# Graph attention on one core: one value product in the middle of every slot, preparation pieces at its end, and the mask's comparison on ScalarE

## The chip, the cores and the metric

The kernel runs on one core of a Trainium2 chip. The metric is device time in microseconds (us), the median of several executions; lower is better. Five engines work side by side: TensorE (PE in the profile, its weight loads PEld), VectorE (DVE), ScalarE (ACT), GpSimd (POOL) and SyncE (SP, which here only issues transfers). Each runs its own list of instructions in order; semaphores order them against each other.

## What is computed

Four layers, each added to its own input: graph attention with a feed-forward block, a mixture of experts, a relational graph layer, and another mixture of experts. Only the first stage, the attention of the first layer, is touched by the change. There are 16 graphs of 512 nodes with 128 features, 8 heads of 16, and a 512x512 matrix of integers per graph:

```python
x = layernorm(x)
allowed = (adj > 0) | (adj.T > 0) | eye
q, k, v = split(x @ Wqkv.T + bqkv)                 # per head
scores = where(allowed, (q / 4) @ k.T, -inf)
ctx = softmax(scores) @ v
```

The rest of the first layer, the experts and the relational layer follow in later stages, on what this stage leaves in memory: the normalised rows, the transposed adjacency, the products ctx, and the expert weights split into two parts of less precision, which GpSimd prepares during the attention.

## The kernel before

All of the stage is in `attend` (from L214). A unit is one graph and 4 of its heads, so there are 32 units, 16 graphs times 2. Each engine runs its own copy of one loop: over `it` from -5 to 31, and inside it over 4 slots `kt` from 0 to 3. In iteration `it` the kernel works on up to four things at once.

*Unit it, by key.* For each slot and each of 4 heads TensorE computes a 128x512 tile of scores with keys on the partitions (`by_key`, L642) into one of 4 PSUM banks `s2`, adds the mask to it by two matmuls of an identity with the mask (`masked_first` L647, `masked_rest` L653), and ScalarE takes the exponential (`exps`, L468). `values` (L663) then multiplies the exponentials of one slot with the values: 4 calls, each recorded as two matmuls, on 32 columns of the array each.

*Unit it+2, by query.* For the row maxima TensorE computes the scores once more with queries on the partitions (`by_query`, L632), 4 tiles per slot, and VectorE adds the mask and takes the maximum of each (`maximum`, L554). These tiles go through 3 PSUM banks `s1`, in a rotation written out in `rotation` (L197) which also hands a bank to one preparation piece per slot. With 3 banks and 5 uses in a slot, tile 0 of a slot takes the bank of tile 2 of the slot before, tile 1 that of tile 3, tile 2 that of the preparation piece, and tile 3 that of tile 0 of its own slot.

*Preparation.* Graph b is prepared in iterations 2b-5 and 2b-4. In the first (`first_of`), after slots 1 and 2 the adjacency is transposed on TensorE (`adj_turned`, L677; ScalarE copies it out, L487), and after slot 3 the normalised x (`x_turned`, L685). In the second (`second_of`) the projections follow (`project` L692, twice, and `project_v` L698); ScalarE takes the high part (`high`, L509) and VectorE the low part (`low`, L573) and the values (`values_in`, L580). After slot 0 stands `maxima_turned` (L669), which turns the finished maxima; ScalarE negates them (L480).

*Units it+3 and it+1.* SyncE brings in the parts of q and k (`load_unit`, L324) and the negated maxima (`shift`, L333).

GpSimd has its own list, one round per graph: `norm(b)` (L404 to L418, small operations that end in a scale and a shift, which ScalarE applies in `normed`, L496), `mask(b)` (L389 adds the adjacency and its transpose, L391 compares with 0 and multiplies by -1e30, L393 clears the diagonal), `clamp(b+2)` (L373, the integers to 0 to 5 in bf16), the load of an expert's weights (L381) and `split(b)` (L426 to L432). SyncE's `store_rows(b)` (L296) waits for the normalised x of graph b, stores it, and only then loads the adjacency of graph b+2 (L291). VectorE's `look(b)` (L589) keeps the largest adjacency value seen.

Inside a slot TensorE's order is this; the value products stand two and two, after slots 0 and 2:

```python
for even in range(0, GH, 2):
    by_key, by_key, masked_first, masked_first        # unit it
    by_query, by_query                                # unit it + 2
    masked_rest, masked_rest
if kt == 0: values(it-1, 2); values(it-1, 3); maxima_turned(it+1)
elif ...:   one preparation piece
if kt == 2: values(it, 0); values(it, 1)
```

Of the kernel before, what the change touches and what calls it, by code (L numbers as in the profile page):

```python
# [213 lines left out]
def attend(nc, x, adj, wqkv, bqkv, identf, identb, xn_d, qk_d, adjT_d, ctx_d, many, packs):  # L214
# [3 lines left out]
    with ExitStack() as c:  # L218
# [9 lines left out]
        noteye = sb("noteye", [P, P], BF16)  # L228
# [3 lines left out]
        r, s, minus = sb("r", [P, 2, NT], F32), sb("s", [P, NT], F32), sb("minus", [P, 2, NT], F32)  # L232
# [23 lines left out]
        weights_in, scaled, ones, cleared = sem("weights_in"), sem("scaled"), sem("ones"), sem("cleared")  # L256
        x_in, adj_in, adj_cast = many_of("x_in", WAYS), many_of("adj_in", 2), sem("adj_cast")
        ln_own, var_ready, root_own, norm_ready, xn_ready, xn_out = sem("ln_own"), sem("var_ready"), sem("root_own"), sem("norm_ready"), sem("xn_ready"), many_of("xn_out", 2)
        adjT_ps, adjT_sb, adjT_out = sem("adjT_ps"), sem("adjT_sb"), many_of("adjT_out", 2)
        merged, closed, nm_ready, seen = sem("merged"), sem("closed"), sem("nm_ready"), sem("seen")  # L260
# [26 lines left out]
        with nc.Block() as block:  # L287
# [77 lines left out]
            def _(pool):  # L365
# [29 lines left out]
                def norm(b):  # L395

                    h, n = b % 2, 7 * b
                    pool.wait_ge(var_ready, b + 1)
                    if b >= 2:
                        pool.wait_ge(xn_ready, b - 1)  # L400
                    if b >= 1:
                        pool.wait_ge(norm_ready, b)
                    mean, var, inv = mv[:, h, :, 0], mv[:, h, :, 1], r[:, h]
                    nc.gpsimd.tensor_scalar(spread[:], var, EPS, None, ALU.add).then_inc(root_own, 1)  # L404
                    pool.wait_ge(root_own, n + 1)
                    nc.gpsimd.tensor_tensor(inv, spread[:], root[:], ALU.pow).then_inc(root_own, 1)
                    pool.wait_ge(root_own, n + 2)
                    nc.gpsimd.tensor_tensor(s[:], inv, inv, ALU.mult).then_inc(root_own, 1)
                    pool.wait_ge(root_own, n + 3)
                    nc.gpsimd.tensor_tensor(s[:], s[:], spread[:], ALU.mult).then_inc(root_own, 1)  # L410
                    pool.wait_ge(root_own, n + 4)
                    nc.gpsimd.tensor_scalar(s[:], s[:], -0.5, 1.5, ALU.mult, ALU.add).then_inc(root_own, 1)
                    pool.wait_ge(root_own, n + 5)
                    nc.gpsimd.tensor_tensor(inv, inv, s[:], ALU.mult).then_inc(root_own, 1)
# [19 lines left out]
                for k in range(AHEAD):  # L434
                    nc.gpsimd.memset(ks[k][:].bitcast(F32), 1.0).then_inc(ones, 1)
                nc.gpsimd.memset(noteye[:], 1.0).then_inc(cleared, 1)
                nc.gpsimd.memset(root[:], -0.5).then_inc(cleared, 1)
# [3 lines left out]
                nc.gpsimd.memset(nothing[:], 0.0).then_inc(cleared, 1)  # L441
                pool.wait_ge(cleared, 5)
                nc.gpsimd.affine_select(out=noteye[:], in_=noteye[:], compare_op=ALU.not_equal, fill=0.0,
                                        base=0, pattern=[[-1, P]], channel_multiplier=1).then_inc(cleared, 1)
                nc.gpsimd.memset(va[:, :, :, :, HD:HD + 1], 1.0).then_inc(cleared, 1)
                load_pack(0)
                pool.wait_ge(cleared, 7)
# [14 lines left out]
            def _(act):  # L462
# [26 lines left out]
                def normed(b):  # L489
                    act.wait_ge(norm_ready, b + 1)  # L490
                    if b >= 2:
                        act.wait_ge(xn_out[b % 2], 16 * (b // 2))
                        act.wait_ge(xT_ps, b - 1)
                    h = b % 2
                    for t in range(NT):
                        ins = nc.scalar.activation(xn[:, h, t], x_raw[:, b % WAYS, t], ACT.Identity, bias=minus[:, h, t:t + 1], scale=r[:, h, t:t + 1])  # L496
                    ins.then_inc(xn_ready, 1)
# [17 lines left out]
                act.wait_ge(scaled, 3)  # L515
                for it in range(FIRST, UNITS):
# [1639 lines left out]
```

## Time and profile before

| | us |
|---|---|
| median of 3 runs | 1984.96 (1984.53 to 1987.58) |
| the profiled execution | 1987.07 |
| its span, first to last instruction | 1985.3 |
| attention, from the span's start to TensorE's last product of it | 651 |
| mean granted TensorE clock | 0.839 of full speed |

The page gives busy shares of the span: TensorE 70%, VectorE 61%, GpSimd 59%, ScalarE 49%. A row of a timeline has the start and the length in us (of the first to the last of the merged instructions), the engine, the line, the operation, what it writes and reads, how many instructions are merged (x), and in brackets the idle time before it and what ended that. A row of groups has the line, the engine, the operation, the shape and the count, then busy us and mean ns of one, then the idle time before.

### The profile page before, as it was taken

The numbers are of one execution on the slowest core, as the hardware profiler recorded it, in microseconds if no ns is written. First come the engines' busy times: TensorE is split into PE (matmuls) and PEld (weight loads), VectorE is DVE, ScalarE is ACT, GpSimd is POOL, SyncE is SP. The second block draws the span as 40 slices with busy tenths as digits, with TensorE's granted clock in tenths as the row PEclk, the third lists the DMA queues.
The fourth block names the chain that finished last, engine by engine and source line by source line (L and its number), as shares of the span: only waits on it lengthen the run. The fifth ranks groups of instructions, "written<-read, shape, count | busy, mean of one in ns | idle before, by whom it ended". The sixth has DMA issues, their size and how long they took to land. (4 is left out here: it accounts for less than half of the span.)

```text
span 1985.3 us, 30666 instructions
## 1 busy us (share of the span) xinstructions
PE 1388.1 (70%) x7629; PEld 823.0 (41%) x7629; DVE 1215.6 (61%) x4477; ACT 970.9 (49%) x1877; POOL 1163.9 (59%) x1035
## 2 busy tenths in 40 slices
PE   1599989999999377667714877526575509999940
PEld 1234334334334244444413555414343407777730
DVE  1567667676674147676653776445766516777747
ACT  1166667666666235333403655324444307887730
POOL 9887787888840325565643777712655633666640
PEclk9599999999999588787857999766666759999975
DMA  5566667767641412321224665352541145666639
GB/s 164 150 196 187 183 182 196 222 202 207 192 142 38 130 56 84 99 91 47 62 95 139 205 199 183 113 167 77 158 139 60 62 146 198 228 237 234 225 105 292
DMA packets 214192, 302.41 MB, mean 152 GB/s; under 512 B 23984, under 2 KB 132528, under 8 KB 209072
## 3 DMA queue, kind: packets, MB, share of 16 engines
q1 hardware_dynamic: 190000, 244.55, 40.5%
q0 software_dynamic: 24064, 56.47, 8.6%
q8 instruction: 42, 0.69, 0.1%
q14 instruction: 86, 0.70, 0.1%
HBM read 186.52 MB, written 114.15 MB: 151 GB/s over the span
## 5 line engine op out<-in xcount | busy, mean ns | idle before, releaser
L1470 POOL DMA_INDIRECT y_d<-e_ys,e_goal x312 | 328.6, 1053 | 208.7 <-DVE e_ys L1538 124.7
L554 DVE CUSTOM_DVE_ANT_0 a_junk<-a_s,a_nm 128x512 bf16<-128x512 f32 x512 | 329.3, 686 | 193.2 <-PE a_s L632 189.0
L468 ACT ACTIVATE a_pt<-a_s 128x512 f32<-128x512 f32 x512 | 279.3, 603 | 158.9 <-PE a_s L653 156.8
L632 PE MATMUL a_s<-a_ks,a_qs 48*128 48x512 f32 x512 | 190.9, 567 | 50.0 <-DVE a_parts L573 27.0
L1577 ACT ACTIVATE e_h_high<-e_ps_h,e_pack 128x512 fp32r<-128x512 f32 x234 | 163.6, 699 | 87.6 <-PE e_ps_h L1614 87.6
L1522 DVE TENSOR_TENSOR e_h_low<-e_h_full,e_h_high 128x512 fp32r<-128x512 f32 x234 | 162.7, 696 | 71.3 <-ACT e_h_full L1578 71.2
L810 POOL DMA_INDIRECT xs_d<-f_xo,f_rslot_i x128 | 123.5, 965 | 80.9 <-DVE f_rslot_i L914 40.9
L1578 ACT ACTIVATE e_h_full<-e_ps_h,e_pack 128x512 f32<-128x512 f32 x234 | 164.1, 701 | 0.0
L810 POOL DMA_INDIRECT xs_d<-g_xo,g_rslot_i x128 | 123.6, 966 | 48.5 <-issue 44.6
L642 PE MATMUL a_s<-a_qs,a_ks 49*128 49x512 f32 x512 | 150.5, 541 | 0.0
L653 PE MATMUL a_s<-a_nm,identb 64*128 64x512 bf16 x512 | 129.9, 391 | 0.5
L391 POOL TENSOR_SCALAR a_nm<-a_nm 128x2048 bf16<-128x2048 bf16 x16 | 126.4, 7899 | 1.4
L663 PE MATMUL a_ps_c<-a_pt,a_va 128*32 128x512 f32 x1024 | 123.5, 598 | 0.0
L632 PEld LDWEIGHTS a_s<-a_ks,a_qs 48*128 48x128 f32 x512 | 74.3, 199 | 101.0 <-DVE a_mx L554 40.3
L373 POOL TENSOR_SCALAR a_adj_b<-a_adj_i 128x2048 bf16<-128x2048 int32 x16 | 113.4, 7090 | 3.8 <-DMA a_adj_i<-adj 2.6
L1583 ACT ACTIVATE e_yT<-e_ps_y,e_pack 128x512 f32<-128x512 f32 x78 | 53.9, 691 | 116.8 <-PE e_ps_y L1614 116.8
L1606 PE MATMUL e_ps_x<-identf,e_xs 128*128 128x128 f32 x312 | 49.3, 282 | 87.4 <-DMA e_xs<-xs_d 87.4
L647 PE MATMUL a_s<-a_nm,identb 64*128 64x512 bf16 x512 | 110.2, 392 | 0.0
L1612 PE MATMUL e_ps_h<-e_xT,e_pack 128*128 128x512 f32 x234 | 102.0, 436 | 9.6 <-DVE e_xT L1517 5.0
L1823 POOL TENSOR_TENSOR g_part<-g_rest,g_part 128x128 bf16<-128x128 f32 x64 | 31.1, 490 | 118.6 <-ACT g_part L1861 117.1
L1612 PE MATMUL e_ps_y<-e_h_high,e_pack 128*128 128x512 f32 x234 | 99.8, 426 | 0.0
L389 POOL TENSOR_TENSOR a_nm<-a_adj_b,a_adjT 128x2048 bf16<-128x2048 bf16 x16 | 65.2, 4076 | 57.6 <-issue 51.1
(301 smaller groups left out, 3284.6 us busy)
## 6 DMA issues: line engine op xcount, KB each, us to landing
e_pack<-split_d SPq DMA_DIRECT2D x39, 1026.5 KB, 5.4
qk_d<-a_parts SPq DMA_DIRECT2D x96, 256.0 KB, 3.1
e_xs<-xs_d SPq DMA_DIRECT2D x78, 260.0 KB, 4.7
e_pack<-split_d SPq DMA_DIRECT2D x39, 513.5 KB, 3.8
a_adj_i<-adj SPq DMA_DIRECT2D x16, 1024.0 KB
a_qs<-qk_d SPq DMA_DIRECT2D x64, 192.0 KB, 5.9
a_ks<-qk_d SPq DMA_DIRECT2D x64, 192.0 KB, 6.5
adjT_d<-a_adjT SPq DMA_DIRECT2D x16, 512.0 KB, 10.2
```

The source lines that it names most:

```text
L391: nc.gpsimd.tensor_scalar(mask_of(b), mask_of(b), 0.0, NEG, ALU.is_le, ALU.mult).then_inc(closed, 1)
L468: nc.scalar.activation(pt[:, m], s2[hh][:], ACT.Exp).then_inc(exp_done, 1)
L554: nc.vector.tensor_tensor_reduce(out=junk[:, n % 4], in0=s1[bank["scores", u, j]][:], in1=mask_of(u // GROUPS)[:, qt], scale=1.0, scalar=- ...
L632: nc.tensor.matmul(take(at)[:], strip(qs[k], hh, SCORE, slice(qt * P, (qt + 1) * P)), strip(ks[k], hh, SCORE, slice(0, N)), start=True, st ...
L642: nc.tensor.matmul(s2[hh][:], strip(ks[k], hh, SCORE + 1, slice(kt * P, (kt + 1) * P)), strip(qs[k], hh, SCORE + 1, slice(0, N)), start=Tr ...
L653: nc.tensor.matmul(s2[hh][:], identb[other], mask_of(u // GROUPS)[other, kt], start=False, stop=True).then_inc(s2_ps, 1)
L810: self.nc.gpsimd.indirect_dma_start(self.xs_d, bass.IndirectOffsetOnAxis(self.slot_i[:, h, k, t:t + 1], 0), rows[:, t], None).then_inc(sel ...
L1470: g.indirect_dma_start(y_d, bass.IndirectOffsetOnAxis(goal[:, h, t:t + 1], 0), ys[:, h, t], None).then_inc(y_out[h], 16)
L1522: v.tensor_tensor(h_low[:, h, f], h_full[:, h, f], h_high[:, h, f].bitcast(F32), ALU.subtract).then_inc(low_sb, 1)
L1577: nc.scalar.activation(h_high[:, h, f], ps_h[n % 4][:], func, bias=bias)
L1578: nc.scalar.activation(h_full[:, h, f], ps_h[n % 4][:], func, bias=bias).then_inc(h_sb, 1)
L1612: nc.tensor.matmul(out, high, rows[0], start=start, stop=False)
```

## The change

The change does five things in `attend`.

1. TensorE: one `values` call stands in the middle of every slot, between its two halves, and belongs to the slot two before. The blocks after slots 0 and 2 are gone. The preparation pieces stay at the slot's end.
2. The mask: GpSimd's comparison (L391) becomes a Relu with bias 1e30 and scale -1e30 on ScalarE (`closed`, after slot 3 of `second_of`). The mask's sign is turned, so `maximum` subtracts, and the mask matmuls use a negative identity `eye_less`. The diagonal is opened by adding the identity.
3. The normalisation: ScalarE's `normed` goes; GpSimd subtracts the mean and multiplies by the scale itself, over 128x512.
4. For graphs 0 and 1 the clamp and the mask run on VectorE, and VectorE makes most of the cleared tiles.
5. GpSimd's `norm(0)` comes first in its list.

```diff
                 def mask(b):
...
-                    nc.gpsimd.tensor_scalar(mask_of(b), mask_of(b), 0.0, NEG, ALU.is_le, ALU.mult).then_inc(closed, 1)
-                    pool.wait_ge(closed, b + 1)
-                    nc.gpsimd.tensor_tensor(diagonal_of(b), diagonal_of(b), wide(noteye[:], [P, NT, P]), ALU.mult).then_inc(nm_ready, 1)
+                    nc.gpsimd.tensor_tensor(diagonal_of(b), diagonal_of(b), wide(identb[:], [P, NT, P]), ALU.add).then_inc(opened, 1)
                 def norm(b):
...
+                    if b >= 2:
+                        pool.wait_ge(xn_out[h], 16 * (b // 2))
+                        pool.wait_ge(xT_ps, b - 1)
...
+                    nc.gpsimd.tensor_tensor(r[:], spread[:], root[:], ALU.pow).then_inc(root_own, 1)
+                    nc.gpsimd.tensor_tensor(xn[:, h], x_raw[:, b % WAYS], mean.broadcast_to(each), ALU.subtract).then_inc(root_own, 1)
...
-                    nc.gpsimd.tensor_tensor(minus[:, h], mean, inv, ALU.mult).then_inc(root_own, 1)
-                    pool.wait_ge(root_own, n + 7)
-                    nc.gpsimd.tensor_scalar(minus[:, h], minus[:, h], -1.0, None, ALU.mult).then_inc(norm_ready, 1)
+                    nc.gpsimd.tensor_tensor(r[:], r[:], s[:], ALU.mult).then_inc(root_done, 1)
+                    pool.wait_ge(root_done, b + 1)
+                    nc.gpsimd.tensor_tensor(xn[:, h], xn[:, h], r[:].rearrange("p (t o) -> p t o", o=1).broadcast_to(each), ALU.mult).then_inc(xn_ready, 1)
...
-                for k in range(AHEAD):
-                    nc.gpsimd.memset(ks[k][:].bitcast(F32), 1.0).then_inc(ones, 1)
...
-                nc.gpsimd.memset(va[:], 0.0).then_inc(cleared, 1)
-                nc.gpsimd.memset(kinds[:], 0.0).then_inc(cleared, 1)
-                clamp(0)
...
+                norm(0)
                 load_pack(0)
+                nc.gpsimd.memset(nothing[:], 0.0).then_inc(pool_consts, 1)
...
                 for b in range(B):
-                    norm(b)
-                    if b == 0:
-                        clamp(1)
-                    mask(b)
+                    if b > 0:
+                        norm(b)
+                    if b >= 2:
+                        mask(b)
                     if b + 2 < B:
                         clamp(b + 2)
...
-                def normed(b):
...
+                def closed(b):
+                    act.wait_ge(opened, b + 1)
+                    at = mask_of(b).rearrange("p t n -> p (t n)")
+                    nc.scalar.activation(at, at, ACT.Relu, bias=far[:], scale=NEG).then_inc(nm_ready, 1)
...
-                            if kt == 2:
-                                normed(b)
-                        elif second_of(it) is not None and kt < 3:
-                            high(second_of(it), kt - 1, s1[bank["work", it, kt]])
+                        elif second_of(it) is not None:
+                            b = second_of(it)
+                            if kt < 3:
+                                high(b, kt - 1, s1[bank["work", it, kt]])
+                            else:
+                                closed(b)
...
                     nc.vector.tensor_tensor_reduce(
...
-                        op0=ALU.add, op1=ALU.max, accum_out=mx[:, u % 2, at:at + 1]).then_inc(max_done, 1)
+                        op0=ALU.subtract, op1=ALU.max, accum_out=mx[:, u % 2, at:at + 1]).then_inc(max_done, 1)
...
+                for k in range(2):
+                    nc.vector.memset(ks[k][:].bitcast(F32), 1.0).then_inc(ones, 1)
+                norm(0)
+                clamp(0)
+                nc.vector.memset(va[:], 0.0).then_inc(cleared, 1)
...
+                nc.vector.memset(kinds[:], 0.0).then_inc(cleared, 1)
...
+                clamp(1)
+                for k in range(2, AHEAD):
+                    nc.vector.memset(ks[k][:].bitcast(F32), 1.0).then_inc(ones, 1)
...
+                        if kt == 2 and first_of(it) in (0, 1):
+                            mask(first_of(it))
...
-                    nc.tensor.matmul(s2[hh][:], identb[mine], mask_of(u // GROUPS)[mine, kt], start=False, stop=False).then_inc(half_masked, 1)
+                    nc.tensor.matmul(s2[hh][:], eye_less[mine], mask_of(u // GROUPS)[mine, kt], start=False, stop=False).then_inc(half_masked, 1)
...
                             if now:
                                 masked_rest(it, kt, even)
                                 masked_rest(it, kt, even + 1)
+                            if even == 0 and NT * it + kt >= 2:
+                                values(*divmod(NT * it + kt - 2, NT))
                         if kt == 0:
-                            if it >= 1:
-                                values(it - 1, 2)
-                                values(it - 1, 3)
                             if 0 <= it + 1 < UNITS:
                                 maxima_turned(it + 1, bank["work", it, 0])
...
-                        if kt == 2 and now:
-                            values(it, 0)
-                            values(it, 1)
```

## Rows read from the trace of the kernel before

**Rows 1.** Timeline of TensorE, 300 to 337 us
```profile
300.10 0.28 PE L669 MATMUL a_s<-identf,a_mx 128*16 128x128 f32 x1
...
303.40 0.49 PE L642 MATMUL a_s<-a_qs,a_ks 49*128 49x512 f32 x2
...
303.78 0.72 PE L632 MATMUL a_s<-a_ks,a_qs 48*128 48x512 f32 x2
...
322.83 0.50 PE L632 MATMUL a_s<-a_ks,a_qs 48*128 48x512 f32 x2 [0.85 <-DVE a_parts L573]
...
335.71 0.28 PE L669 MATMUL a_s<-identf,a_mx 128*16 128x128 f32 x1
```

**Rows 2.** Timeline of VectorE, 300 to 337 us
```profile
303.25 0.69 DVE L554 CUSTOM_DVE_ANT_0 a_junk<-a_s,a_nm 128x512 bf16<-128x512 f32 x1
...
304.51 0.69 DVE L554 CUSTOM_DVE_ANT_0 a_junk<-a_s,a_nm 128x512 bf16<-128x512 f32 x1 [0.57 <-PE a_s L632]
...
306.35 0.69 DVE L554 CUSTOM_DVE_ANT_0 a_junk<-a_s,a_nm 128x512 bf16<-128x512 f32 x1
...
311.92 1.41 DVE L589 TENSOR_TENSOR a_kinds<-a_kinds,a_adj_b 128x2048 bf16<-128x2048 bf16 x1
```

**Rows 3.** Timeline of TensorE in three narrow stretches: 298.2, 300.0 and 304.0 us
```profile
297.92 0.39 PE L653 MATMUL a_s<-a_nm,identb 64*128 64x512 bf16 x2
298.24 0.64 PE L663 MATMUL a_ps_c<-a_pt,a_va 128*32 128x512 f32 x4
...
299.55 0.61 PE L663 MATMUL a_ps_c<-a_pt,a_va 128*32 128x512 f32 x4
...
304.34 0.39 PE L653 MATMUL a_s<-a_nm,identb 64*128 64x512 bf16 x1
```

**Rows 4.** GpSimd: timeline from 300 us, and one group of 100 to 560 us
```profile
308.16 4.08 POOL L389 TENSOR_TENSOR a_nm<-a_adj_b,a_adjT 128x2048 bf16<-128x2048 bf16 x1 [4.25 <-issue]
...
321.61 7.09 POOL L373 TENSOR_SCALAR a_adj_b<-a_adj_i 128x2048 bf16<-128x2048 int32 x1
...
336.44 0.23 POOL L404 TENSOR_SCALAR a_spread<-a_mv 128x4 f32<-128x4 f32 x1 [0.27 <-DVE a_mv L569]
...
338.71 0.20 POOL L414 TENSOR_TENSOR a_r<-a_r,a_s 128x4 f32<-128x4 f32 x1
...
L428 POOL TENSOR_TENSOR a_w_low<-a_w_raw,a_w_high 128x512 fp32r<-128x512 f32 x6 | 7.7, 1279 | 0.5
```

**Rows 5.** ScalarE: timeline from 300 us; groups of 690 to 740 and of 0 to 36 us
```profile
307.01 1.02 ACT L487 COPY a_adjT<-a_s 128x1024 bf16<-128x1024 bf16 x1
307.90 1.66 ACT L496 ACTIVATE a_xn<-a_x_raw,a_minus,a_r 128x128 f32<-128x128 f32 x4
...
L1226 ACT ACTIVATE f_hT<-f_up,f_b1c 128x512 f32<-128x512 f32 x16 | 11.0, 688 | 12.1 <-PE f_up L1370 12.1
...
L512 ACT ACT_TABLE_LOAD x1 | 1.3, 1283 | 2.4 <-PEq L2096 2.4
```

**Rows 6.** SyncE's queue: timeline from 300 us, the adjacency's load
```profile
310.58 0.55 SPq L291 DMA_DIRECT2D a_adj_i<-adj  x1
```

**Rows 7.** Timeline of all engines, the start of the stage, 0 to 112 us
```profile
10.90 0.31 ACT L512 ACTIVATE a_wq<-a_wT 128x128 f32<-128x128 f32 x1 [7.21 <-DMA a_bv<-bqkv]
...
20.45 0.87 DVE L566 BATCH_NORM_STATS2 a_stats<-a_x_raw 128x6 f32<-128x128 f32 x4 [20.45 <-POOL a_va L445]
...
64.75 0.55 SPq L291 DMA_DIRECT2D a_adj_i<-adj  x1
64.83 1.53 PE L632 MATMUL a_s<-a_ks,a_qs 48*128 48x512 f32 x3
...
76.91 7.09 POOL L373 TENSOR_SCALAR a_adj_b<-a_adj_i 128x2048 bf16<-128x2048 int32 x1 [2.42 <-DMA a_adj_i<-adj]
...
97.11 0.80 PE L642 MATMUL a_s<-a_qs,a_ks 49*128 49x512 f32 x2
```

**Rows 8.** Timeline of TensorE at 580 us, where unit 27 begins
```profile
580.02 0.50 PE L642 MATMUL a_s<-a_qs,a_ks 49*128 49x512 f32 x2
```

More of the change, by code:

```diff
@@ L254, in attend @@
         bank = rotation()
-        weights_in, scaled, ones, cleared = sem("weights_in"), sem("scaled"), sem("ones"), sem("cleared")
+        weights_in, scaled, ones, cleared, pool_consts = sem("weights_in"), sem("scaled"), sem("ones"), sem("cleared"), sem("pool_consts")
         x_in, adj_in, adj_cast = many_of("x_in", WAYS), many_of("adj_in", 2), sem("adj_cast")
-        ln_own, var_ready, root_own, norm_ready, xn_ready, xn_out = sem("ln_own"), sem("var_ready"), sem("root_own"), sem("norm_ready"), sem("xn_ready"), many_of("xn_out", 2)
+        ln_own, var_ready, root_own, root_done, xn_ready, xn_out = sem("ln_own"), sem("var_ready"), sem("root_own"), sem("root_done"), sem("xn_ready"), many_of("xn_out", 2)
         adjT_ps, adjT_sb, adjT_out = sem("adjT_ps"), sem("adjT_sb"), many_of("adjT_out", 2)
-        merged, closed, nm_ready, seen = sem("merged"), sem("closed"), sem("nm_ready"), sem("seen")
+        merged, opened, nm_ready, seen = sem("merged"), sem("opened"), sem("nm_ready"), sem("seen")
         xT_ps, xT_sb, qk_ps, hi_ready, parts_ready = (sem(n) for n in ("xT_ps", "xT_sb", "qk_ps", "hi_ready", "parts_ready"))
@@ L398, in norm @@
                     pool.wait_ge(var_ready, b + 1)
+                    if b >= 1:
+                        pool.wait_ge(xn_ready, b)
                     if b >= 2:
[L400 to L403, printed above, removed]
+                        pool.wait_ge(xn_out[h], 16 * (b // 2))
+                        pool.wait_ge(xT_ps, b - 1)
@@ L404, in norm @@
+                    mean, var = mv[:, h, :, 0:1], mv[:, h, :, 1]
+                    each = [P, NT, D]
                     nc.gpsimd.tensor_scalar(spread[:], var, EPS, None, ALU.add).then_inc(root_own, 1)
                     pool.wait_ge(root_own, n + 1)
-                    nc.gpsimd.tensor_tensor(inv, spread[:], root[:], ALU.pow).then_inc(root_own, 1)
-                    pool.wait_ge(root_own, n + 2)
-                    nc.gpsimd.tensor_tensor(s[:], inv, inv, ALU.mult).then_inc(root_own, 1)
+                    nc.gpsimd.tensor_tensor(r[:], spread[:], root[:], ALU.pow).then_inc(root_own, 1)
@@ L589, in look, with clamp, mask @@
                     nc.vector.tensor_tensor(kinds[:], kinds[:], adj_b[:, b % 2].rearrange("p t m -> p (t m)"), ALU.max).then_inc(seen, 1)
+                def clamp(b):
+                    dve.wait_ge(adj_in[b % 2], 16)
+                    nc.vector.tensor_scalar(adj_b[:, b % 2], adj_i[:, b % 2], 0.0, 5.0, ALU.max, ALU.min).then_inc(adj_cast, 1)
+                def mask(b):
+                    dve.wait_ge(adj_cast, b + 1)
+                    dve.wait_ge(adjT_sb, 2 * b + 2)
+                    nc.vector.tensor_tensor(mask_of(b), adj_b[:, b % 2], adjT[:, b % 2], ALU.add).then_inc(merged, 1)
+                    dve.wait_ge(merged, b + 1)
+                    nc.vector.tensor_tensor(diagonal_of(b), diagonal_of(b), wide(identb[:], [P, NT, P]), ALU.add).then_inc(opened, 1)
+                for k in range(2):
[3 more added lines that the diff above has]
+                nc.vector.memset(va[:], 0.0).then_inc(cleared, 1)
+                dve.wait_ge(cleared, 1)
+                nc.vector.memset(va[:, :, :, :, HD:HD + 1], 1.0).then_inc(cleared, 1)
+                nc.vector.memset(kinds[:], 0.0).then_inc(cleared, 1)
+                dve.wait_ge(cleared, 3)
+                clamp(1)
+                for k in range(2, AHEAD):
+                    nc.vector.memset(ks[k][:].bitcast(F32), 1.0).then_inc(ones, 1)
                 dve.wait_ge(weights_in, 48)
                 dve.wait_ge(scaled, 3)
-                dve.wait_ge(cleared, 7)
                 for it in range(FIRST, UNITS):
@@ L605, in _ @@
                                 maximum(u, kt * GH + hh)
-                        if kt == 0 and first_of(it) is not None:
+                        if kt == 0 and first_of(it) is not None and first_of(it) > 0:
                             norm(first_of(it))
+                        if kt == 2 and first_of(it) in (0, 1):
+                            mask(first_of(it))
                         if kt == 3 and first_of(it) is not None:
@@ L652, in masked_rest @@
                     pe.wait_ge(half_masked, TILES * u + kt * GH + hh + 1)
-                    nc.tensor.matmul(s2[hh][:], identb[other], mask_of(u // GROUPS)[other, kt], start=False, stop=True).then_inc(s2_ps, 1)
+                    nc.tensor.matmul(s2[hh][:], eye_less[other], mask_of(u // GROUPS)[other, kt], start=False, stop=True).then_inc(s2_ps, 1)
                 def values(u, kt):
@@ L703, in _ @@
                 pe.wait_ge(scaled, 3)
+                pe.wait_ge(pool_consts, 4)
                 for it in range(FIRST, UNITS):
```

39 lines of the change are left out of this document (16 added, 23 removed).

## The prediction

> **What bounds the kernel now.** I read the page's slices first: attention fills the first third of the span, and TensorE shows nines there nearly throughout, although all four compute engines have work. So the question is what TensorE waits for inside that busy share, and the timeline of one batch (one graph, two units, eight slots) answers it. From one transpose of maxima to the next but one lie 35.61 us [rows 1], 4.45 per slot. A stall is in there: the query pair of a slot that follows a projection sits 0.85 us until VectorE has written the low part [rows 1]. Others hide in durations: where the fourth maximum of a slot starts at 303.25 and ends at 303.94 [rows 2], the query pair issued at 303.78 takes 0.72 [rows 1], because its second tile needs that maximum's bank, and its mask product comes only at 304.34 [rows 3]. VectorE in turn sits idle until the next pair's tiles arrive [rows 2]. So neither engine is full; they wait for each other through three banks.
>
> The opening is a second place. The first query tiles of unit 0 start at 64.83 and unit 0 by key at 97.11 [rows 7]; till then GpSimd's list is the clock (constants, clamp, norm, mask, clamp, split, norm).
>
> **The slot after the change.** With value products after the first half, I walk once round the waiting loop, from the start of the fourth maximum of a slot.
> - To the second mask product of the next slot's first pair: 304.34 - 303.25 = 1.09 [rows 2, 3].
> - From there to the value products: 298.24 - 297.92 = 0.32 [rows 3].
> - Value products of one slot, 8 matmuls. The block of 16 takes 298.24 to 300.10 = 1.86, its last four 0.55 [rows 1, 3], so each of the other three groups of four 0.44, and 8 take 0.99.
> - From the next key product to the query pair 303.78 - 303.40 = 0.38, and on to its first maximum 304.51 - 303.78 = 0.73 [rows 1, 2].
> - One maximum on, to the fourth again: 0.61, a third of 306.35 - 304.51, the first to the fourth of a slot [rows 2].
>
> The sum is 1.09 + 0.32 + 0.99 + 0.38 + 0.73 + 0.61 = 4.12 per slot, whatever preparation piece stands at its end, as long as TensorE's own work fits: two halves of at most 0.94 (303.40 to 304.34, a short wait included) [rows 1, 3], 0.99, and a piece of about 1 make 3.9. The 0.85 stall for the low part goes, because the value products, 0.99, now pass where the pair sat. What is late next is the fourth maximum. The lower bound is 3.74, if the key products run beside the values' last pass and the 0.38 vanishes; the upper is 4.45, today's mean. I take 4.12, since each piece is a measured row of the same sequence.
>
> Here a rule of the chip speaks against the change. The last four of a block cost 0.55 against 0.44 for the others [rows 1, 3], 0.11 per block, and the change makes four blocks per unit of two. The Trainium skill (TensorEngine Tiling (Array Packing), Key Properties) says that a change of the tiling mode drains the engine; the 32-column values between 64-row products change it twice per block. The trace agrees with 0.11 per block; the page gives no figure.
>
> **ScalarE.** It loses `normed`, 1.66 per batch, and gains the Relu over 2048 columns. 1024 columns take 1.02 [rows 5], so at most 2.04, and at least the 1.66 it replaces; I take 2.0. Four exponentials need at most 4 x 0.69 (the 512-column row) [rows 5], so at most 0.7 spills into the next slot, which has 1.3 spare: nothing. The wait is new: behind `closed` stand the next slot's exponentials, and TensorE's key products wait for those. `closed` comes five slots, 20.6 us, after the transposed copy, and GpSimd's add ends 4.2 after that copy with a quarter-size pass behind it; some 15 us of lateness are covered. The copy of ctx in slot 1 now waits for value products of its own slot: they end 1.09 + 0.32 + 0.99 = 2.4 into the walk, the pair of exponentials ahead of it at about 2.5, so it is hidden. A reload of activation tables would cost twice 1.28 per batch [rows 5]; I take none, for Relu runs later in a stage with square roots and no load between [rows 5].
>
> **GpSimd.** The comparison goes, two passes over 128x512 come, 1.28 each by the nearest row [rows 4] with 0.08 between. norm(b) then takes 2.47 (336.44 to 338.91) + 2.72 = 5.2. SyncE's adjacency load now hangs on that: 1.0 to its issue as before (309.56 to 310.58) [rows 5, 6], landing L, then clamp to next norm 336.44 - 321.61 = 14.8 [rows 4]. The round is 21.0 + L, and while the packs are 512 wide instead of 1024, two passes take 1.28 instead of about twice that [rows 4], some 2.2 less (an estimate). L is at most 11.0 in the steady part (310.58 to 321.61) [rows 4, 6] and was 12.1 once in the opening (64.75 to 76.85) [rows 7]. So 29.8 or 32.0, under eight slots of 4.12 = 33.0: hidden. SyncE's other transfers of that round (x out, x in, transposed adjacency out) move with it, to an earlier place, and nothing waits for them sooner.
>
> **One new collision.** `look` ran 311.92 to 313.33 and GpSimd's add 308.16 to 312.24 [rows 2, 4]: it ended 1.09 after the add. It waited for it. Now the add begins 0.14 after the transposed copy (308.03) [rows 4, 5], which is 1.68 after its slot's fourth maximum at 306.35 [rows 2], and `look` ends 1.68 + 0.14 + 4.08 + 1.09 = 6.99 after that maximum; the next slot's first maximum stands behind it. The loop has that slot's fourth maximum at 2 x 4.12 = 8.24; behind `look` it starts at 6.99 + 3 x 0.61 = 8.82. Price 0.6 per batch. (Bounds: 0, if the add moves ahead, to 3.5, if it begins just before `look` and all of its 4.08 passes, less the 0.6 that `look` can be late for nothing; I take the present order.) The Trainium skill (SBUF — State Buffer, section on its two separate sides) describes this as an exclusive lock on a port pair that VectorE and GpSimd share; the trace agrees with the 1.09.
>
> **Steady part.** Units 0 to 26 took 580.02 - 97.11 = 482.9 [rows 7, 8], 13.5 batches of 35.61 = 480.7 and 2.2 at the start. Now 108 x 4.12 + 13 x 0.6 + 2.2 = 455.0: 27.9 saved. Units 27 to 31 have no preparation; two value blocks of 1.86 in each of the last two, of which about half may hide, give 0 to 3.7, and I take 1.5.
>
> **Opening.** x of graph 0 is in by 10.9 (weights asked for later were in) [rows 7]. Statistics 0.9 and aggregates: 12.2 at the latest. Then norm(0) 5.2, issue 1.0, landing 12.1, clamp 7.1, pack and wide split less 2.2, that is 14.8 - 7.1 - 2.2 = 5.5, norm(1) 5.2, and about 1 for x's transposes: 49.3 against 64.83, so 15.5 saved. Before all this, the new waits of TensorE and ScalarE for GpSimd's constants are over long before the weights are in. VectorE's clamps and memsets lie beside this: GpSimd took 7.1 for a clamp [rows 7], and VectorE's 128x2048 pass took 1.4 [rows 2]; even at the former they end before the landing at 30. If the landing takes 8 and x came at 6, 24 are saved; if unit 0's parts or the landing take 7 longer, 8.
>
> **Sum.** 27.9 + 1.5 + 15.5 = 44.9. The profiled execution took 1987.07, 2.1 above the median; it would come to 1942.2, and the median to 1940.
>
> **Rivals.**
> - *The loop is shorter.* At 3.74 per slot 41 more are saved: 1899. For it: key and mask products overlap when side by side. Against: after the value block ending at 300.10 the next product starts only then [rows 1, 3].
> - *The maximum costs more with a subtraction.* Two of them are in the loop. 0.15 more each brings 4.42 per slot; 1940 + 108 x 0.3 = 1972. One form of it is in the trace, so nothing speaks for it but that the other form has not been seen. This is also how the change would fail to do what it says.
> - *Slower: the adjacency's landing becomes the clock.* GpSimd's round holds the chain norm, load, clamp, split, next norm; beyond L = 12.6 it exceeds the batch of 33.6. Over 8 wide and 5.5 narrow batches the loss is 13.5 L - 182, which eats the 44.9 at L = 16.8. At L = 18 the time is 2001. For it: 12.1 has been seen, and shorter batches press the same traffic together. Against: the steady rows are all at 11.0 or less, and the load now starts ahead of the transposed store.
> - *Nothing.* The opening waits for unit 0's parts as long as before and slots stay at 4.45: 1981 to 1988.
>
> **How the numbers follow.** The forecast gets 0.60 (1922 to 1960 by the bounds of look, opening and a loop between 4.0 and 4.25), the shorter loop 0.12, the costlier maximum 0.13, the landing 0.08, nothing 0.07. The range 1905 to 1972 leaves out the landing, nothing, and part of the shorter loop. About 0.2% (4 us) is what a measurement can tell from no change: faster 0.86, same 0.06, slower 0.08.
>
> **What would show it.** Right: query pairs stalled by the fourth maximum in every slot, none by the low part; eight slots in about 33.5; first query tiles near 49; GpSimd idle before each clamp, waiting for the adjacency. Wrong: slots under 3.9 (loop), maxima over 0.69, GpSimd never idle and norm late (landing), a table load in the stage, `look` at 1.4.

## The result, and the profile after

The changed kernel takes 1939.11 us (median of 4 runs, 1929.97 to 1944.47); the ratio to the kernel before is 0.9756, 95% interval 0.9723 to 0.9789. The prediction was 1940, in the range 1905 to 1972. The total is right. Its terms are less so, as this table shows. It is read off the two profiled executions, at the first key product of units 0, 1, 27 and 30 and at TensorE's last product of the stage (before: 97.11, 117.00, 580.02, 621.76 and 650.86 us; after: 74.88, 94.48, 535.94, 579.52 and 606.96).

| stretch, us | before | after | saved | predicted |
|---|---|---|---|---|
| opening, to unit 0 | 97.1 | 74.9 | 22.2 | 15.5 |
| units 0 to 26 | 482.9 | 461.1 | 21.8 | 27.9 |
| units 27 to 29 | 41.7 | 43.6 | -1.8 | |
| units 30, 31 | 29.1 | 27.4 | 1.7 | 1.5 for 27 to 31 |
| the later stages | 1334.4 | 1335.7 | -1.3 | 0 |
| span | 1985.3 | 1942.7 | 42.6 | 44.9 |

The first line to read is one of the page's costliest groups, the query products:

```profile
L653 PE MATMUL a_s<-a_ks,a_qs 48*128 48x512 f32 x512 | 191.7, 580 | 9.1 <-DVE a_parts L568 3.1
```

In all 512 of them TensorE stood idle for 9.1 us, 3.1 of it for a low part (two waits of 1.56, both in the opening); the 0.85 us stall that stood in front of such a pair in every batch [rows 1] is gone. What is late instead shows best in VectorE's timeline from 301 us on, where these are the fourth maxima of nine slots and the one `look` between them:

```profile
302.07 0.69 DVE L549 CUSTOM_DVE_ANT_0 a_junk<-a_s,a_nm 128x512 bf16<-128x512 f32 x1
...
306.21 0.69 DVE L549 CUSTOM_DVE_ANT_0 a_junk<-a_s,a_nm 128x512 bf16<-128x512 f32 x1
...
310.34 0.69 DVE L549 CUSTOM_DVE_ANT_0 a_junk<-a_s,a_nm 128x512 bf16<-128x512 f32 x1
...
314.48 0.69 DVE L549 CUSTOM_DVE_ANT_0 a_junk<-a_s,a_nm 128x512 bf16<-128x512 f32 x1
...
315.09 2.04 DVE L584 TENSOR_TENSOR a_kinds<-a_kinds,a_adj_b 128x2048 bf16<-128x2048 bf16 x1
...
318.89 0.68 DVE L549 CUSTOM_DVE_ANT_0 a_junk<-a_s,a_nm 128x512 bf16<-128x512 f32 x1
...
323.02 0.69 DVE L549 CUSTOM_DVE_ANT_0 a_junk<-a_s,a_nm 128x512 bf16<-128x512 f32 x1
...
327.35 0.69 DVE L549 CUSTOM_DVE_ANT_0 a_junk<-a_s,a_nm 128x512 bf16<-128x512 f32 x1
...
331.69 0.69 DVE L549 CUSTOM_DVE_ANT_0 a_junk<-a_s,a_nm 128x512 bf16<-128x512 f32 x1
...
336.05 0.69 DVE L549 CUSTOM_DVE_ANT_0 a_junk<-a_s,a_nm 128x512 bf16<-128x512 f32 x1
```

The distances are 4.14, 4.13, 4.14, 4.41, 4.13, 4.33, 4.34 and 4.36: the predicted loop of 4.12 in four slots, a longer one behind `look`, and three slots (where the projections stand) that are longer by 0.2. They add up to 33.98, one batch. This is the measure used below, "from fourth maximum to fourth maximum"; slots cut at TensorE's first product mix a slot's wait with the piece before it. TensorE's timeline of the same stretch shows both kinds of slot:

```profile
310.31 0.51 PE L663 MATMUL a_s<-a_qs,a_ks 49*128 49x512 f32 x2
310.66 0.39 PE L668 MATMUL a_s<-a_nm,a_eye_less 64*128 64x512 bf16 x2
310.70 0.89 PE L653 MATMUL a_s<-a_ks,a_qs 48*128 48x512 f32 x2
311.14 0.68 PE L674 MATMUL a_s<-a_nm,a_eye_less 64*128 64x512 bf16 x2
311.75 1.06 PE L684 MATMUL a_ps_c<-a_pt,a_va 128*32 128x512 f32 x8
...
325.63 0.50 PE L663 MATMUL a_s<-a_qs,a_ks 49*128 49x512 f32 x2
325.97 0.39 PE L668 MATMUL a_s<-a_nm,a_eye_less 64*128 64x512 bf16 x2
326.02 0.58 PE L653 MATMUL a_s<-a_ks,a_qs 48*128 48x512 f32 x2
326.44 0.40 PE L674 MATMUL a_s<-a_nm,a_eye_less 64*128 64x512 bf16 x2
326.77 1.13 PE L713 MATMUL a_s<-a_xT,a_wT 128*128 128x512 f32 x2
327.83 0.50 PE L663 MATMUL a_s<-a_qs,a_ks 49*128 49x512 f32 x2
...
328.97 1.07 PE L684 MATMUL a_ps_c<-a_pt,a_va 128*32 128x512 f32 x8
329.97 0.50 PE L663 MATMUL a_s<-a_qs,a_ks 49*128 49x512 f32 x2
```

At 310.70 the query pair takes 0.89: it waits for the bank of the fourth maximum, as it did before [rows 1]. At 326.02 the pair takes 0.58 and waits for nothing; a half of a slot (325.63 to 326.77, 1.14), the projection (to 327.83, 1.06), another half (to 328.97, 1.14) and the value products (1.00 to the next key product at 329.97) follow one another without a gap: 4.34.

GpSimd's and ScalarE's rows [rows 4, 5] have these in their place. First GpSimd's timeline:

```profile
311.98 4.08 POOL L390 TENSOR_TENSOR a_nm<-a_adj_b,a_adjT 128x2048 bf16<-128x2048 bf16 x1 [3.29 <-issue]
316.13 2.02 POOL L392 TENSOR_TENSOR a_nm<-a_nm,identb 128x512 bf16<-128x512 bf16 x1
319.33 7.08 POOL L374 TENSOR_SCALAR a_adj_b<-a_adj_i 128x2048 bf16<-128x2048 int32 x1 [1.17 <-DMA a_adj_i<-adj]
```

`look` ends 1.07 after the add, as predicted (1.09). The clamp waits 1.17 for the adjacency, also as predicted, and no product of TensorE waits for the clamp. ScalarE's mask pass:

```profile
332.17 2.00 ACT L489 ACTIVATE a_nm<-a_nm,a_far 128x2048 bf16<-128x2048 bf16 x1
```

It takes the predicted 2.00, and no table is loaded for it. The opening, from the timeline of all engines [rows 7 is that of before]:

```profile
8.93 0.87 DVE L561 BATCH_NORM_STATS2 a_stats<-a_x_raw 128x6 f32<-128x128 f32 x4 [4.26 <-DMA a_x_raw<-x]
...
16.82 0.55 SPq L292 DMA_DIRECT2D a_adj_i<-adj  x1
...
24.77 7.10 POOL L374 TENSOR_SCALAR a_adj_b<-a_adj_i 128x2048 bf16<-128x2048 int32 x1 [7.24 <-DMA a_adj_i<-adj]
...
40.76 1.04 POOL L418 TENSOR_TENSOR a_xn<-a_xn,a_r 128x512 f32<-128x512 f32 x1
...
41.85 1.12 PE L706 MATMUL a_s<-identf,a_xn 128*128 128x128 f32 x4 [15.78 <-POOL a_xn L418]
...
42.90 1.54 PE L653 MATMUL a_s<-a_ks,a_qs 48*128 48x512 f32 x3
...
74.88 0.79 PE L663 MATMUL a_s<-a_qs,a_ks 49*128 49x512 f32 x2
```

The first query tiles start at 42.90 (64.83 before), still behind GpSimd's list: adjacency, clamp, split, norm(1). From there to unit 0 by key it is 32.0 us (32.3 before). In that stretch and in the first half of unit 0 TensorE's granted clock is at its lower level, 0.50 of full speed (1.2 of 2.4 GHz): it is 0.50 from 50 to 100 us before and from 30 to 80 after, and 1.00 to the end of the steady part from 110 and from 90 on. So the key pair at 74.88 takes 0.79 where the same pair takes 0.50 later. The change moved this slow stretch to an earlier time and did not shorten it.

### The profile page after: what moved, and what is told of

Read it like the earlier page. It is cut to its first block and busy times, and to the rows that moved or that the text cites. A ratio compares the mean times of both kernels' runs of the same rounds, so it can differ in the third digit from the quotient of the medians.

```text
span 1942.7 us, 30592 instructions
## 1 busy us (share of the span) xinstructions
PE 1404.0 (72%) x7617; PEld 813.0 (42%) x7629; DVE 1242.7 (64%) x4490; ACT 977.1 (50%) x1829; POOL 1044.1 (54%) x1007
## 5 line engine op out<-in xcount | busy, mean ns | idle before, releaser
L549 DVE CUSTOM_DVE_ANT_0 a_junk<-a_s,a_nm 128x512 bf16<-128x512 f32 x512 | 333.8, 686 | 145.0 <-PE a_s L653 144.5
L828 POOL DMA_INDIRECT xs_d<-g_xo,g_rslot_i x128 | 123.7, 966 | 48.6 <-issue 44.9
L684 PE MATMUL a_ps_c<-a_pt,a_va 128*32 128x512 f32 x1024 | 136.5, 605 | 0.0
L674 PE MATMUL a_s<-a_nm,a_eye_less 64*128 64x512 bf16 x512 | 131.1, 391 | 0.9
L663 PE MATMUL a_s<-a_qs,a_ks 49*128 49x512 f32 x512 | 130.8, 507 | 0.0
L374 POOL TENSOR_SCALAR a_adj_b<-a_adj_i 128x2048 bf16<-128x2048 int32 x14 | 99.2, 7083 | 32.2 <-DMA a_adj_i<-adj 31.9
L1630 PE MATMUL e_ps_h<-e_xT,e_pack 128*128 128x512 f32 x234 | 101.8, 435 | 9.1 <-DVE e_xT L1535 5.8
L663 PEld LDWEIGHTS a_s<-a_qs,a_ks 49*128 49x128 f32 x512 | 48.4, 185 | 138.6 <-ACT a_pt L464 115.8
L668 PE MATMUL a_s<-a_nm,a_eye_less 64*128 64x512 bf16 x512 | 101.6, 392 | 0.0
L1631 PE MATMUL e_ps_h<-e_xT,e_pack 128*128 128x512 f32 x234 | 94.1, 402 | 0.0
L1632 PE MATMUL e_ps_h<-e_xT,e_pack 128*128 128x512 f32 x234 | 94.1, 402 | 0.0
```

Source lines behind the costliest of these rows:

```text
L549: nc.vector.tensor_tensor_reduce(out=junk[:, n % 4], in0=s1[bank["scores", u, j]][:], in1=mask_of(u // GROUPS)[:, qt], scale=1.0, scalar=- ...
L663: nc.tensor.matmul(s2[hh][:], strip(ks[k], hh, SCORE + 1, slice(kt * P, (kt + 1) * P)), strip(qs[k], hh, SCORE + 1, slice(0, N)), start=Tr ...
L674: nc.tensor.matmul(s2[hh][:], eye_less[other], mask_of(u // GROUPS)[other, kt], start=False, stop=True).then_inc(s2_ps, 1)
L684: mm = nc.tensor.matmul(ps_c[32 * hh:32 * hh + 32, :], va[:, b % WAYS, kt, g * GH + hh], pt[:, kt * GH + hh], start=(kt == 0), stop=(kt == ...
L828: self.nc.gpsimd.indirect_dma_start(self.xs_d, bass.IndirectOffsetOnAxis(self.slot_i[:, h, k, t:t + 1], 0), rows[:, t], None).then_inc(sel ...
L1630: nc.tensor.matmul(out, high, rows[0], start=start, stop=False)
```

## The experiments

The theory taken to the chip: the opening and the steady part are separate gains; the steady one comes from the place of the value products alone, and what is left of a slot there is either the loop of the fourth maximum (4.13) or TensorE's own work (4.34). Stage times of all runs, from their traces like the table above (two profiled executions of the changed kernel). The later stages, which no edit touches, took between 1324 and 1336 us in these executions, so what an edit is worth is read from the stages of the attention, more than from medians a few us apart:

| kernel | first key product | unit 0 | batch | units 27 to 29 | units 30, 31 |
|---|---|---|---|---|---|
| before | 97.1 | 19.9 | 35.62 | 41.7 | 29.1 |
| changed | 74.9, 75.4 | 19.6, 19.7 | 33.96, 33.94 | 43.6, 43.5 | 27.4 |
| middle_alone | 97.2 | 18.6 | 33.97 | 43.6 | 27.5 |
| all_but_middle | 75.1 | 21.4 | 35.59 | 41.7 | 29.1 |
| half_maxima | 74.1 | 19.2 | 32.69 | 39.8 | 27.4 |
| look_early | 75.2 | 16.2 | 33.68 | 43.6 | 27.4 |
| middle_where_projected | 74.6 | 18.3 | 33.63 | 41.8 | 29.1 |
| norm_first | 67.5 | 19.7 | 33.96 | 43.6 | 27.4 |
| three_together | 68.0 | 16.9 | 33.66 | 41.8 | 29.1 |
| half_projections | 72.1 | 20.2 | 33.32 | 43.8 | 27.4 |
| best | 68.0 | 16.2 | 33.67 | 41.7 | 27.8 |

**The value products alone.**

```diff
+                            if even == 0 and NT * it + kt >= 2:
+                                values(*divmod(NT * it + kt - 2, NT))
-                            if it >= 1:
-                                values(it - 1, 2)
-                                values(it - 1, 3)
-                        if kt == 2 and now:
-                            values(it, 0)
-                            values(it, 1)
```

> The kernel before with the value products in the middle of each slot and nothing else of the change. My theory: the steady gain comes from the place of the value products alone, since GpSimd's old list (31.4 us of work a batch: 28.3 from its add to its next norm, 3.1 for the norm) still fits under 33.95. Batches then fall from 35.61 to about 34, 23.9 us are saved over units 0 to 26, some 2 are lost in units 27 to 29, the opening keeps its 97.1: about 1963 us, ratio 0.989. Rival A (GpSimd's old list becomes the clock, so the mask had to leave it first): batches stay over 35, 1977 to 1985. Rival B (the steady gain is that of mask and norm moved, the value products add nothing): 1985 or a little more.

1963.85 us, ratio 0.9895 (0.9857 to 0.9934). Batches of 33.97, as in the whole change. GpSimd's old list is no clock: its add at 333.30 has 2.76 us of idle time before it.

```profile
333.30 4.08 POOL L389 TENSOR_TENSOR a_nm<-a_adj_b,a_adjT 128x2048 bf16<-128x2048 bf16 x1 [2.76 <-issue]
337.47 7.95 POOL L391 TENSOR_SCALAR a_nm<-a_nm 128x2048 bf16<-128x2048 bf16 x1
```

**All the rest of the change.** The diff is the one above, the other way round, on the changed kernel.

> The changed kernel with the value products put back to their old places (two blocks after the first and two after the third slot of a unit); norm, mask and clamps stay as changed. My theory: the opening keeps its 21.9 us, the batches go back to about 35.6, units 27 to 29 get their 2.1 back: 1985 - 22 = 1963, ratio 0.989. Rival A (part of the steady gain comes from the mask and norm moved): batches at 34.3 to 35, 1947 to 1957. Rival B (the opening's gain is handed back later): about 1980.

1962.0 us, ratio 0.9874 (0.9835 to 0.9912). Batches of 35.59, and the opening's gain is kept. In TensorE's timeline the old stall is back:

```profile
302.28 0.50 PE L653 MATMUL a_s<-a_ks,a_qs 48*128 48x512 f32 x2 [0.85 <-DVE a_parts L568]
```

The two gains add: 0.9895 x 0.9874 = 0.977. Moving the mask's comparison to ScalarE and two passes of the norm to GpSimd is worth nothing in the steady part.

**The loop: two of four maxima over half the columns.**

```diff
+                    w = N // 2 if hh >= 2 else N
-                        out=junk[:, n % 4], in0=s1[bank["scores", u, j]][:], in1=mask_of(u // GROUPS)[:, qt],
+                        out=junk[:, n % 4, 0:w], in0=s1[bank["scores", u, j]][:, 0:w], in1=mask_of(u // GROUPS)[:, qt, 0:w],
```

> The changed kernel with the third and fourth maximum of each slot over half the columns (the other half of these maxima is left out). My theory: the slots without a projection are set by the loop through the fourth maximum, the slots with a projection by TensorE's own work. So slots three and four of a batch's first unit (4.12, 4.16) fall to about 3.8, where TensorE's own 3.28 and the transposes bind, and the projection slots stay at 4.34 and 4.36; what look delays is made up faster. A batch falls from 33.95 to 32.3 to 33.3, the time to about 1924 (1918 to 1931). Rival A (TensorE's own work sets all slots): no change, 1937 to 1941. Rival B (the loop sets all slots): eight slots fall by 0.6 each, 29 us a batch, about 1875.

1916.93 us, ratio 0.9654 (0.9615 to 0.9693). These are fourth maxima in VectorE's timeline:

```profile
300.45 0.42 DVE L550 CUSTOM_DVE_ANT_0 a_junk<-a_s,a_nm 128x256 bf16<-128x256 f32 x1
...
304.29 0.42 DVE L550 CUSTOM_DVE_ANT_0 a_junk<-a_s,a_nm 128x256 bf16<-128x256 f32 x1
...
304.63 2.88 DVE L585 TENSOR_TENSOR a_kinds<-a_kinds,a_adj_b 128x2048 bf16<-128x2048 bf16 x1
...
321.33 0.42 DVE L550 CUSTOM_DVE_ANT_0 a_junk<-a_s,a_nm 128x256 bf16<-128x256 f32 x1
...
325.70 0.42 DVE L550 CUSTOM_DVE_ANT_0 a_junk<-a_s,a_nm 128x256 bf16<-128x256 f32 x1
```

300.45 to 304.29 is 3.84 where the changed kernel has 4.13; 321.33 to 325.70 is a projection slot, 4.37 as in the changed kernel; the others stay at 4.33. So the slots have two different limits, as expected. The batch came out inside its bounds; the time is a little under them, because units 27 to 29 shrank too (3.7 us), which the expectation had left out. `look`, which now starts earlier beside the same add, grew to 2.88.

**TensorE's own work: half projections.**

```diff
-                    nc.tensor.matmul(take(at)[:], w, xT[:, b % 2], start=True, stop=True).then_inc(qk_ps, 1)
+                    nc.tensor.matmul(take(at)[:, 0:N // 2], w, xT[:, b % 2, 0:N // 2], start=True, stop=True).then_inc(qk_ps, 1)
-                    for t in range(NT):
+                    for t in range(NT // 2):
```

(the second pair of lines in `project_v`)

> The changed kernel with the three projection pieces of a batch (queries, keys, values) over half of their columns or tiles; the other half is left out. ScalarE's and VectorE's passes over the pieces stay whole. My theory: from fourth maximum to fourth maximum the three projection slots take 4.33, 4.33 and 4.37 because TensorE's own work fills them (3.28 and a piece of 1.06); with a piece of about 0.55 that is 3.8, and the loop of the fourth maximum binds at 4.13 there too. A batch falls from 33.95 to about 33.3, the time by 8.5 us over 13 batches: about 1930. Rival A (the passes that clear the piece's bank, ScalarE's 0.69 and VectorE's 0.75, set these slots): they stay at 4.33, no change. Rival B (TensorE's own work binds there and nothing else is near): they fall to 3.8, 32.3 a batch, about 1917.

1925.89 us, ratio 0.9686 (0.9654 to 0.9719). Fourth maxima of the projection slots:

```profile
317.16 0.69 DVE L549 CUSTOM_DVE_ANT_0 a_junk<-a_s,a_nm 128x512 bf16<-128x512 f32 x1
...
321.30 0.69 DVE L549 CUSTOM_DVE_ANT_0 a_junk<-a_s,a_nm 128x512 bf16<-128x512 f32 x1
...
325.43 0.69 DVE L549 CUSTOM_DVE_ANT_0 a_junk<-a_s,a_nm 128x512 bf16<-128x512 f32 x1
...
329.56 0.69 DVE L549 CUSTOM_DVE_ANT_0 a_junk<-a_s,a_nm 128x512 bf16<-128x512 f32 x1
```

4.14, 4.13, 4.13: with a shorter piece the loop binds there too, and no lower. The batch is the expected 33.32. The median lies 4 us under the expected 1930, and not through the batches: the opening is 3 us shorter. The edit did that too, for the pieces of graph 1 stand in the opening, where TensorE runs at half speed (by the durations, key pairs of 0.79 in this run as well; its profile shows a granted clock of 1.00 there, which these contradict). The first of them in TensorE's timeline, in the changed kernel:

```profile
47.77 2.08 PE L713 MATMUL a_s<-a_xT,a_wq 128*128 128x512 f32 x2
```

and here:

```profile
47.54 1.22 PE L713 MATMUL a_s<-a_xT,a_wq 128*128 128x256 f32 x2
```

The next product starts 2.00 and 1.15 us after these. Three such pieces give 2.6, and from the first query tiles to unit 0 it is 29.4 for 32.0. The expectation had counted the batches alone.

**`look` earlier.**

```diff
-                        if kt == 3 and first_of(it) is not None:
+                        if kt == 1 and first_of(it) is not None:
                             look(first_of(it))
```

> The changed kernel with look(b) after the second slot of the batch's first unit instead of the fourth, so that it ends before GpSimd's 4.08 us add begins. My theory: look took 2.04 us because it waits for the add, and pushes the two slots behind it (4.23 and 4.79, where 3.48 and 4.1 are open to them); alone it takes 1.2 to 1.4 and, next to the norm's small passes, delays the third slot by at most 0.8. 0.4 to 0.8 us a batch, 6 to 11 in all: about 1931. Rival A (look costs VectorE's time wherever it stands): no change, 1937 to 1941. Rival B (it now blocks the norm's last pass, and so the x transposes): a loss of up to 1 us a batch, 1940 to 1953.

1930.47 us, ratio 0.9725 (0.9687 to 0.9763). In the stage it saves 7 us, as expected, but 3.4 of them in unit 0 and only 0.28 in each batch. In unit 0 `look` had waited (3.02), but that is not the whole gain: TensorE also came to full speed sooner there (granted clock 1.00 from 80 to 85 us, 0.50 in the changed kernel), and its key pairs take 0.50 from 3.8 us into the unit and not from 10.9. What brought that forward was not tried; in `best` it is the same (3.7). In the batches, all fourth maxima but those of projection slots are now 4.12 to 4.14 apart, so 0.29 was the whole price of `look` in a batch. VectorE's row and three of GpSimd's:

```profile
302.11 1.22 DVE L584 TENSOR_TENSOR a_kinds<-a_kinds,a_adj_b 128x2048 bf16<-128x2048 bf16 x1
```

```profile
301.83 0.20 POOL L410 TENSOR_TENSOR a_s<-a_r 128x4 f32<-128x4 f32 x1
302.11 1.28 POOL L412 TENSOR_TENSOR a_s<-a_s,a_spread 128x4 f32<-128x4 f32 x1
...
311.42 1.17 POOL L392 TENSOR_TENSOR a_nm<-a_nm,identb 128x512 bf16<-128x512 bf16 x1
```

**The changed kernel once more**, unedited, beside the next three on one chip:

> The changed kernel itself, beside the three that follow, on the same chip: ratio 0.976 again. No theory differs here; it is the base for the other three.

1937.84 us, ratio 0.9768 (0.9743 to 0.9793).

**Value products in the middle only beside projections.**

```diff
+                middle = lambda it: second_of(it) is not None
-                            if even == 0 and NT * it + kt >= 2:
+                            if even == 0 and middle(it) and NT * it + kt >= 2:
```

(and the old two places where `middle(it)` is false)

> The changed kernel with the value products in the middle only in units that hold projections; in the units that hold transposes of adjacency and x, and from unit 27 on, they stand in their old two places of eight matmuls more each. My theory: the middle place pays only where a query pair waits for a low part; elsewhere it costs two more blocks of value products a unit, 0.4 us each (0.11 for the block and 0.29 since a half of a slot can't overlap what follows). A batch is then 16.41 (first unit as before) and 16.98 (second as now), 33.4 for 33.95, 7.3 us over 13 batches; units 27 to 29 give back 2.1: ratio to the changed kernel 0.995, some 9.4 us less. Rival A (blocks cost 0.11 each and no more, the loop of the fourth maximum sets all slots): no change in the batches, within 2 us of the changed kernel. Rival B (a unit in the old order ends late and the next pays): up to 5 us slower.

1934.1 us, ratio 0.9745 (0.9718 to 0.9772), beside the 0.9768 of the changed kernel: intervals that overlap. The expectation failed. Its 33.4 added a first unit of before and a second unit of after that were cut at the transposes of maxima; cut at the first key products the first unit takes 16.4 in the old order and 16.3 in the new, so there was nothing to win in it. The batch of 33.63 is what `look` costs less. Units 27 to 29 gave back 1.8 of the expected 2.1, and units 30 and 31 lost 1.7. Unit 0 became 1.4 shorter, which the expectation had not counted. In units 27 to 29, TensorE's timeline shows the price of a block. Old places (this kernel), a half behind which another half follows:

```profile
549.19 0.51 PE L663 MATMUL a_s<-a_qs,a_ks 49*128 49x512 f32 x2
549.54 0.39 PE L668 MATMUL a_s<-a_nm,a_eye_less 64*128 64x512 bf16 x2
549.58 0.59 PE L653 MATMUL a_s<-a_ks,a_qs 48*128 48x512 f32 x2
550.01 0.40 PE L674 MATMUL a_s<-a_nm,a_eye_less 64*128 64x512 bf16 x2
550.05 0.59 PE L663 MATMUL a_s<-a_qs,a_ks 49*128 49x512 f32 x2
```

It takes 0.86, because the next key products start beside the last mask products. A half before value products or a projection takes 1.14.

**The opening: norm(1) first.**

```diff
                 for b in range(B):
-                    if b > 0:
-                        norm(b)
                     if b >= 2:
+                        norm(b)
                         mask(b)
+                    if b == 0:
+                        norm(1)
```

> The changed kernel with GpSimd's norm(1) ahead of clamp(2) in the opening. My theory: after the change the opening still waits on GpSimd's list alone: x of graph 1 is turned at 42 when norm(1) ends, and the first query tiles follow in TensorE's order. With norm(1) from 26.5 to 31.5 they start near 33 to 36, unless unit 0's parts come later: 6 to 9 us less, and the rest as it was: about 1931. Rival A (the parts of unit 0 land near 40, they or the next clamp are the clock): 0 to 2 us less. Rival B (clamp(2) and (3), 6 us later, hold up norm(2) or the transposes): no change, or up to 3 us slower.

1932.04 us, ratio 0.9749 (0.972 to 0.9777). The opening is 7.8 us shorter, the rest is the same. The waiting is now for unit 0's parts:

```profile
35.55 1.22 PE L654 MATMUL a_s<-a_ks,a_qs 48*128 48x512 f32 x3 [1.86 <-DMA a_ks<-qk_d]
```

**Three edits together**: the last two, and

```diff
-                        if kt == 3 and first_of(it) is not None:
+                        if kt == 2 and first_of(it) is not None:
                             look(first_of(it))
```

> The changed kernel with three edits: value products in the middle only where projections stand, norm(1) ahead of clamp(2) in the opening, and look after the third slot of the batch's first unit, where VectorE waits beside a block of value products. My theory: the first two add (9.4 and 7), look adds 0 to 4 as it ends before GpSimd's add: about 1920, ratio to before 0.967. Rival A (they share one cover and don't add): 1928 to 1932. Rival B (look at its new place delays the fourth slot by its 1.2, 13 times): about 1936.

1926.94 us, ratio 0.9709 (0.9682 to 0.9737), faster than the changed kernel. It missed the expected 1920, since the mixed order brought about half of what was counted, and `look` nothing more in the batches beside it (33.66 and 33.63).

**The best of these**: norm(1) first, `look` as in look_early, and the old places in units 27 to 29 alone.

```diff
-                middle = lambda it: second_of(it) is not None
+                middle = lambda it: not 27 <= it <= 29
```

> The changed kernel with norm(1) ahead of clamp(2) in the opening, look after the second slot of the batch's first unit, and the old places of the value products in units 27 to 29 alone. My theory, from the stages of the runs before: opening 7.8 less, unit 0 3.4 less (look waited 3.0 there for GpSimd's add), 13 batches of 0.28 make 3.6, units 27 to 29 1.8, all of them at different times, so they add: 16.6 less than the changed kernel, about 1922, ratio to before 0.968. Rival A (look's gain in unit 0 goes when the opening is shorter, since GpSimd's add then falls elsewhere): 3 less gained, about 1925. Rival B (units 30 and 31 lose what 27 to 29 gain): about 1924.

1923.49 us, ratio 0.9687 (0.9661 to 0.9713), faster than before and than the changed kernel, whose interval it does not touch. The stage ends at 591.5 for 607.3: 15.8 saved of the expected 16.6.

## Why the prediction was right, and where two errors hid each other

*The loop.* Right to the hundredth: 4.12 walked, 4.13 measured. Halved maxima shortened it, halved projections brought other slots down to it.

*"As long as TensorE's own work fits."* This step failed. The prediction had "two halves of at most 0.94, 0.99, and a piece of about 1 make 3.9"; measured are 1.14 + 1.00 + 1.14 + 1.06 = 4.34. The 0.94 ran from the first key product only to the start of the second mask product, whose own time was left out. A half that follows hides it: its key products start 0.04 after the second mask pair (550.01 to 550.05). A projection or a value block starts 0.33 after that pair (326.44 to 326.77). Three slots are longer by 0.21 to 0.24, 0.7 a batch. The rule weighed there, that a change of tiling mode drains TensorE (the Trainium skill, TensorEngine Tiling (Array Packing), Key Properties), agrees with the rows: 1.14 before a block, 0.86 before another half. The 0.11 per block taken for it was only the part behind the block. With the 0.28 ahead of it a block costs 0.39. Units 28 and 29, with two blocks more each and no piece, lost 0.83 each (13.84 and 13.87 before, 14.67 and 14.70 after), 0.41 a block. In the slots that the loop sets it costs nothing, which is why the old order won nothing there.

*`look`.* Right mechanism, half the size: 0.29 for 0.6. Its end was at 317.13, 6.79 behind the fourth maximum at 310.34 (6.99 predicted), and the next maximum started at 317.06.

Together, 13 batches x (0.7 - 0.3) = 5.2, and unit 0 0.9 longer than counted: units 0 to 26 took 461.1 and not 455.0. The 2.2 that the prediction carried over for the start was read in a unit whose first two slots run at the lower clock in both kernels (key pairs from 0.79, and 0.50 from the third slot on), which it did not name.

*Tail.* 1.5 predicted, -0.2 measured: units 30 and 31 gained what was taken, and units 27 to 29, taken at nothing, lost it.

*Opening.* 22.2 for 15.5. The list was right, step for step: norm(0) 10.30 to 15.82, issue 1.0, clamp 7.1, pack and split 5.3, norm(1) 4.6. Two inputs were bounds from [rows 7], and both came out better: x was in by 8.93, so the statistics were done 2 earlier, and the adjacency landed 7.95 after its issue, not 12.1, so 4.1 earlier. The prediction had named that case (24 saved), but set its number on the other end. Its step from the first query tiles to unit 0, moved as a whole without a reason given, held (32.3 and 32.0). The opening's edits (norm(0) first; clamps, masks and clearing on VectorE) were not run one by one.

So 6.7 too little in the opening and 6.1 too much in the steady part cancel, and that they do is luck. A right total did not confirm the terms; the runs did.

*ScalarE and GpSimd.* Right: `closed` takes 2.00 and is hidden; the slots of all_but_middle and of before are the same, so the move costs and brings nothing there. The round of GpSimd has slack, and the norm waits 3.67 for VectorE's statistics. The norm is 4.6, not 5.2, as its new passes take 1.03 and 1.04.

*Signs and rivals.* Query pairs wait for the fourth maximum in five slots of eight, not in every slot. The shorter loop and the costlier maximum are out (4.13; 0.69). The landing is out: 9.6 (309.71 to 319.33), 1.2 of waiting, nothing behind it. "Nothing" is out.

## What to carry to other kernels

When a stage is a ring of waits through a few banks, walk the ring, and also add up the busiest engine's list to the end of its last instruction, slot by slot: the longer of the two counts in each slot. A duration read in a stretch where the next work overlaps it must not be used where the next work can't. Take the change apart into its two halves on the chip even when the total comes out right.

## What the runs showed that had not been expected

VectorE and GpSimd block each other in both directions. Alone, `look` takes 1.22; beside GpSimd's add it takes 1.4 to 3.4, by where it starts, and always ends 1.07 to 1.09 after the add. GpSimd's diagonal pass takes 1.17 alone and 2.02 behind `look`; a pass of 128x4 values takes 0.20, and 1.28 while `look` runs. This agrees with the lock that the Trainium skill describes (SBUF — State Buffer, section on its two separate sides), and it adds that the smallest pass can pay for the longest.

One case is open: in the opening VectorE's mask pass of 1.15 took 3.09 (27.28 to 30.37) while GpSimd's clamp of one input ran (24.77 to 31.87), and ended 1.5 before it. With norm(1) ahead of that clamp such a pass took 1.22. The end is no accident: in all seven runs with a clamp(2) there, the pass of 128x2048 from two inputs that stood beside it (in look_early `look`) ended 5.60 us after the clamp's start, wherever between 1.5 and 2.7 us after that start it had begun, and the two-input passes behind it ran undelayed beside the rest of the clamp (`look` 1.22 from 30.75). What held it for part of the clamp alone was not tried.
